# Block attention with normalised probabilities and a moved output projection, and a head projection split by input chunks

## The diff under test

In block attention the probabilities of a block are divided by the sums of their rows on VectorE, half of the heads at a time, before they are transposed. The values become the stationary operand (32 columns of a head) and the transposed probabilities the moving one, with the four heads of a group written to the four groups of 32 PSUM partitions; the result comes out transposed, so that the transposes of the mixed values, and the division after them, go. The output projection of block i-1 is issued between the projections of q and k of block i+2. The order within a turn on each engine is changed, the tokens are normalised three blocks ahead, and the inverse roots of the tokens' variances are taken block by block. In head attention the fill "x" is split by input chunks: its first part is the first chunk for q, k and both token halves, and its second part the other two chunks. The core of the diff:

```diff
+                def divide(n, half):
+                    both = slice(PAIRS[half][0], PAIRS[half][1] + 1)
+                    by_bank = "p (c r) -> p c r"
+                    mine = inv[:].rearrange(by_bank, r=4)[:, :, both]
+                    dve.wait_ge(prob_ready, 2 * n + half + 1)
+                    nc.vector.reciprocal(mine, psum[:].rearrange(by_bank, r=4)[:, :, both]).then_inc(inv_ready, 1)
+                    dve.wait_ge(inv_ready, 2 * n + half + 1)
+                    part = prob[:].rearrange("p (c r) k -> p c r k", r=4)[:, :, both]
+                    nc.vector.tensor_tensor(part, part, mine.unsqueeze(3).to_broadcast([P, CH, 2, P]),
+                                            ALU.mult).then_inc(normed, 1)
...
-                def turn(i, u, project, later):
-                    if later == 2:
-                        low(i + 2)
-                    inverse(i)
-                    if project:
+                    nc.vector.tensor_copy(token_stats[:, blk], tmv[:])
+                    nc.vector.tensor_scalar(tvar[:, blk], tmv[:, 0, 1:2], 1e-5, None, ALU.add).then_inc(token_var, 1)
+                def turn(i, u):
+                    maxima(i)
+                    if exists(i + 3):
+                        norm(i + 3)
+                    if exists(i - 1):
                         add(i - 1)
-                    divide(i)
-                    if project:
+                    for half in range(2):
+                        divide(i, half)
+                    if exists(i + 2):
+                        mean_square(i + 2)
+                    if exists(i + 3):
+                        low(i + 3)
+                    if exists(i + 2):
+                        rotate(i + 2)
+                    if exists(i - 1):
                         statistics(i - 1)
-                    if later:
-                        maxima(i + 1)
-                    if later == 2 and (not isinstance(i, int) or i + 3 < BLOCKS):
-                        norm(i + 3)
-                    if later == 2:
-                        rotate(i + 2)
...
-                    act.wait_ge(pt_psum, n + 1)
                     for q in range(CH):
+                        act.wait_ge(pt_psum, CH * n + q + 1)
...
-                    act.wait_ge(qkt_psum, n + 1)
-                    three(q_t[:], b_ht)
-                    three(k_t[:], b_s[0]).then_inc(qkt_ready, 1)
+                    for w, (dst, src) in enumerate(((k_t, b_s[0]), (q_t, b_s[1]))):
+                        act.wait_ge(qkt_psum, 2 * n + w + 1)
+                        three(dst[:], src).then_inc(qkt_ready, 1)
                 def copy_mixed(n):
-                    act.wait_ge(mt_psum, n + 1)
-                    three(mixed_t[:], b_v).then_inc(mt_ready, 1)
+                    act.wait_ge(av_psum, n + 1)
+                    three(mixed_t[:], b_ht).then_inc(mt_ready, 1)
...
-                def turn(i, u, project, later):
-                    if later == 2:
-                        copy_h(i + 2)
+                def turn(i, u):
+                    if exists(i - 1):
+                        copy_mixed(i - 1)
+                    exponentials(i)
+                    if exists(i + 2):
+                        squares(i + 2)
+                    if exists(i + 3):
+                        copy_h(i + 3)
                     copy_prob(i)
-                    if later:
+                    if exists(i + 1):
                         copy_qk(i + 1)
-                    copy_mixed(i)
-                    if later:
-                        exponentials(i + 1)
-                    if later == 2:
-                        squares(i + 2)
+                    if exists(i + 2):
                         copy_v(i + 2, u)
...
-                def make_qkv(n):
+                def make_qkv(n, between=None):
                     pe.wait_ge(ht_ready, n + 1)
+                    if not known(n) or n:
+                        pe.wait_ge(parts, 2 * n)
                     for w, dst in enumerate((b_q, b_k, b_v)):
-                        if w == 2:
-
-                            pe.wait_ge(mt_ready, n + 1)
+                        if w == 1 and between is not None:
+                            project(between)
+                        if w == 2 and (not known(n) or n):
+                            pe.wait_ge(v_ready, n)
...
-                    for j, head in enumerate(ORDER):
-                        if j % 4 == 0:
-                            pe.wait_ge(pt_ready, CH * n + j // 4 + 1)
-                        d = slice(head * HD, (head + 1) * HD)
-                        last = nc.tensor.matmul(b_s[3][:, d], prob_t[:, j], v[u][:, d], start=True, stop=True)
+                    pe.wait_ge(pt_ready, CH * n + CH)
+                    pe.wait_ge(v_ready, n + 1)
+                    pe.wait_ge(ht_ready, n + 4 if exists(n + 3) else BLOCKS)
+                    if not known(n) or n:
+                        pe.wait_ge(out_done, n)
+                    for head in range(HEADS):
+                        c, r = divmod(head, 4)
+                        last = nc.tensor.matmul(b_ht[HD * r:HD * (r + 1), c * P:(c + 1) * P],
+                                                v[u][:, head * HD:(head + 1) * HD], prob_t[:, ORDER.index(head)],
+                                                start=True, stop=True)
                     last.then_inc(av_psum, 1)
-                def turn_mixed(n):
-                    pe.wait_ge(mixed_ready, n + 1)
-
-                    pe.wait_ge(out_done, n + 1)
-                    three(b_v, mixed).then_inc(mt_psum, 1)
-
-                def project(n, newest_v):
-                    pe.wait_ge(mt_ready, n + 3)
-
-                    pe.wait_ge(v_ready, newest_v + 1)
...
-                def turn(i, u, before, later):
-                    if later == 2:
-                        turn_h(i + 2)
+                def turn(i, u):
+                    if exists(i + 2):
+                        make_qkv(i + 2, between=i - 1 if exists(i - 1) else None)
+                    else:
+                        project(i - 1)
+                    if exists(i + 3):
+                        turn_h(i + 3)
                     turn_prob(i)
-                    if before:
-                        project(i - 1, i + 1 if later else END)
+                    if exists(i + 1):
+                        turn_qk(i + 1)
                     mix(i, u)
-                    if later:
-                        turn_qk(i + 1, last=(later == 1))
-                    if not before:
-                        pe.wait_ge(v_ready, 2)
-                    turn_mixed(i)
-                    if later:
+                    if exists(i + 1):
                         scores(i + 1)
...
-                def project(u, k, w):
-
-                    for ci in range(CH):
-                        for f in range(2):
-                            at = HD * (2 * w + f)
-                            cols = (CH * w + ci) * HD
-                            last = nc.tensor.matmul(b_z[at:at + HD], w_kept[u][:, k, cols:cols + HD],
-                                                    h_t[u][:, ci, f * HALF:(f + 1) * HALF], start=(ci == 0),
-                                                    stop=(ci == CH - 1))
+                def project(u, k, chunks):
+                    for ci in chunks:
+                        for w in range(2):
+                            for f in range(2):
+                                at = HD * (2 * w + f)
+                                cols = (CH * w + ci) * HD
+                                last = nc.tensor.matmul(b_z[at:at + HD], w_kept[u][:, k, cols:cols + HD],
+                                                        h_t[u][:, ci, f * HALF:(f + 1) * HALF], start=(ci == 0),
+                                                        stop=(ci == CH - 1))
...
-                    project(u, k, 0)
+                    project(u, k, range(1))
...
-                        last = project(u, k, 1)
+                        last = project(u, k, range(1, CH))
...
```

More of the change, by code:

```diff
@@ L858, in block_attention @@
         inv = sb(mem, "d_inv", [HEADS])
-        mixed = sb(mem, "d_mixed", [C])
         mixed_t = sb(mem, "d_mixed_t", [CH, P])
@@ L890, in block_attention @@
         inv_ready = sem("d_inv_ready")
+        normed = sem("d_normed")
         pt_psum = sem("d_pt_psum")
@@ L906, in block_attention, with known, exists, turns @@
         END = BLOCKS - 1
-        HALVES = [[4 * c + r for c in range(CH) for r in pair] for pair in ((0, 1), (2, 3))]
+        PAIRS = ((0, 1), (2, 3))
+        HALVES = [[4 * c + r for c in range(CH) for r in pair] for pair in PAIRS]
         ORDER = HALVES[0] + HALVES[1]
[L911 to L919, removed]
+        def known(n):
+            return isinstance(n, int)
+        def exists(n):
+            return not known(n) or 0 <= n < BLOCKS
+        def turns(turn):
+            def run(eng):
+                turn(0, 0)
+                with eng.Fori(0, (BLOCKS - 4) // 2) as j:
```

(105 more changed lines are left out.)

10 lines of the change are left out of this document (3 added, 7 removed).

## What the kernel has to compute

```python
# block attention: 64 blocks of 128 tokens, 12 heads of 32 values
qkv = xb @ w_qkv
q, k, v = jnp.split(qkv, 3, axis=-1)
q, k = (rms(q), rms(k))
q, k, v = (heads(q), heads(k), heads(v))
q = q * cos + _rotate(q) * sin
k = k * cos + _rotate(k) * sin
att = jnp.einsum('bgnqd,bgnkd->bgnqk', q, k) * scale
att = jnp.where(mask, att, -jnp.finfo(att.dtype).max)
att = jax.nn.softmax(att, axis=-1)
y = jnp.einsum('bgnqk,bgnkd->bgnqd', att, v)
y = y @ w_proj            # added to the block's tokens
# head attention: 8 images x 6 kept heads, 1024 tokens each
q = proj(Wq, bq) * m
k = proj(Wk, bk) * m
scores = jnp.einsum('bhqd,bhkd->bhqk', q, k) / jnp.sqrt(jnp.float32(D))
probs = jax.nn.softmax(scores, axis=-1)
```

## Baseline

| What | us |
|---|---|
| time, median of 3 runs (range) | 4144.46 (4140.5 to 4157.84) |
| the profiled execution's own time | 4143.26 |
| its span in the profile | 4141.4 |
| TensorE matmuls busy over the span | 3621.5 |
| VectorE busy over the span | 2639.4 |
| ScalarE busy over the span | 2239.2 |
| GpSimd busy over the span | 1394.0 |
| mean granted TensorE clock, share of full speed | 0.941 |

### One profiled run, no edit

One profiled execution on the slowest core, in us unless ns is written; L12 is line 12 of the kernel. 1 busy time (PEld: TensorE's weight loads), 2 busy tenths in 40 slices (PEclk: granted clock), 3 DMA queues, 4 the chain that ended last, 5 costly groups with the idle time before them and its releaser, 6 DMA issues. The chain is left out here.

```text
span 4141.4 us, 65000 instructions
## 1 busy us (share of the span) xinstructions
PE 3621.5 (87%) x18190; PEld 2114.5 (51%) x18190; DVE 2639.4 (64%) x4975; ACT 2239.2 (54%) x5328; POOL 1394.0 (34%) x1435
## 2 busy tenths in 40 slices
PE   7789999999999993599999999937898889988995
PEld 4344444444444442488778787713344434434442
DVE  4478888888888886454545555415566566666663
ACT  3344444444444443255555555515777776767772
POOL 2144444444444434311111111120043442433536
PEclk9999999999999996699999999958999999999996
DMA  9999998899989973100000000021222322222121
GB/s 359 345 381 332 353 337 326 332 346 345 336 332 343 341 291 100 56 12 13 13 13 11 13 13 13 14 79 36 77 63 57 86 63 57 72 81 59 50 63 39
DMA packets 230565, 647.34 MB, mean 156 GB/s; under 512 B 31142, under 2 KB 127942, under 8 KB 229958
## 3 DMA queue, kind: packets, MB, share of 16 engines
q0 software_dynamic: 82944, 453.02, 29.2%
q1 hardware_dynamic: 147398, 191.91, 15.0%
HBM read 520.21 MB, written 79.18 MB: 145 GB/s over the span
## 5 line engine op out<-in xcount | busy, mean ns | idle before, releaser
L668 PE MATMUL b_acc<-b_sampled,b_w 128*128 128x512 f32 x2592 | 1209.9, 594 | 0.0
L603 DVE SCALAR_TENSOR_TENSOR b_mix<-b_got,b_weight,b_mix 128x384 f32<-128x384 f32 x1728 | 1060.6, 620 | 231.7 <-ACT b_mix L626 140.2
L559 POOL DMA_INDIRECT b_got<-corner_table,b_index x576 | 586.0, 1017 | 775.2 <-DVE b_mix L603 621.4
L1829 DVE TENSOR_REDUCE e_neg_top<-e_next 128x1 f32<-128x1024 f32 x384 | 469.7, 1224 | 323.0 <-PE e_next L2097 293.8
L668 PEld LDWEIGHTS b_acc<-b_sampled,b_w 128*128 128x128 f32 x2592 | 449.2, 191 | 346.8 <-issue 346.8
L635 ACT ACTIVATE b_sampled<-b_tps 128x384 f32<-128x384 f32 x576 | 282.2, 490 | 565.7 <-PE b_tps L686 565.7
L1975 ACT ACTIVATE e_prob<-e_s 128x512 f32<-128x512 f32 x768 | 416.6, 597 | 200.1 <-PE e_s L2109 197.2
L1960 ACT ACTIVATE e_unused<-e_next,e_neg_top 128x1024 bf16<-128x1024 f32 x384 | 428.8, 1117 | 117.9 <-DVE e_neg_top L1829 107.2
L626 ACT ACTIVATE b_mix<-b_got,b_weight 128x384 f32<-128x384 f32 x576 | 354.4, 615 | 160.6 <-ACT b_sampled L635 105.1
L686 PEld LDWEIGHTS b_tps<-ident,b_mix 128*128 128x128 f32 x1728 | 222.8, 141 | 370.9 <-issue 327.3
L1100 ACT ACTIVATE d_prob<-d_back,d_neg_top 128x128 f32<-128x128 f32 x768 | 268.9, 389 | 176.6 <-DVE d_neg_top L1002 176.6
(11 more groups left out here) (199 smaller groups left out, 5100.9 us busy)
## 6 DMA issues: line engine op xcount, KB each, us to landing
corner_table<-y SPq DMA_DIRECT2D x32, 1536.0 KB, 15.1
e_stack<-e_high SPq DMA_DIRECT2D x384, 64.0 KB, 2.0
a_x<-in_x SPq DMA_DIRECT2D x8, 1536.0 KB, 10.5
c_x<-in_x SPq DMA_DIRECT2D x16, 768.0 KB, 4.4
tokens<-y SPq DMA_DIRECT2D x64, 192.0 KB, 1.9
e_tok<-tokens SPq DMA_DIRECT2D x8, 1536.0 KB, 7.0
e_stack<-e_low SPq DMA_DIRECT2D x192, 64.0 KB, 2.0
e_w_t<-tokens SPq DMA_DIRECT2D x8, 1536.0 KB, 7.3
```

The lines of the kernel that those rows point to most:

```text
L559: nc.gpsimd.indirect_dma_start(out=got[t % SLOTS][:], out_offset=None, in_=table[:, :], in_offset=bass.IndirectOffsetOnAxis(ap=index[g][:, ...
L603: ins = nc.vector.scalar_tensor_tensor(dst[:], src[:, q * C:(q + 1) * C], weight[g][:, q, k, i:i + 1], dst[:], ALU.mult, ALU.add)
L668: last = nc.tensor.matmul(acc[g][co][:], w_conv[:, k, ci, co * P:(co + 1) * P], sampled[s % 2][:, ci], start=(k == 0 and ci == 0), stop=(k ...
L1829: nc.vector.reduce_max(neg_top[s % 2][:, t:t + 1], b_next[t % 2][:], AX.X, negate=True).then_inc(top_ready, 1)
```

## Expected

TensorE was taken to bound both block attention and head attention. The terms summed as 4144 - 147 - 100 = 3897 us, taken as 3895 us, with a range of 3840 to 3965 us.

## Timing with the edit

Change in run time: -6.8%.

| | us, median | ratio to before, 95% interval |
|---|---|---|
| before | 4147.8 (4140.5 to 4157.84) | |
| after | 3860.89 (3853.26 to 3878.36) | 0.9317 [0.9287, 0.9346] |

The changed kernel is faster by 287 us. The profiled execution of it took 3876.09 us, with a span of 3874.2 us and a mean granted TensorE clock of 0.923 (before 0.941). The first matmul of head attention starts at 2504.94 us instead of 2740.17 us, so 235 us of the difference between the two profiles' spans (267 us) come from what lies ahead of it and 32 us from head attention.

A forecast was written before the change was run, and what follows sets the result against it.

The forecast's parts named there:

- the two terms of the sum: Block attention gives back 64 x 2.3 = 147 us; head attention 120 us less, counted as 100 us.
- The work removed in block attention: Block attention, TensorE's turn: 14.2 us less 1.8 for mixing and 0.56 for transposes, leaving 11.8 us of work.
- four products running abreast: Block attention's mixing: 24 instructions of 128 columns take about 1.0 us, from eight of 512 taking 1.06 us in head attention.
- I leave TensorE about 1.1 us of waiting: Block attention, each turn: division stands between exponentials and transposes, q, k, v made meanwhile; a turn is then 12.9 us.
- VectorE would carry the division: Block attention: VectorE goes from 8.0 to 9.3 us a turn, still below TensorE.
- nearly all on TensorE's path: Head attention: the 2.5 us saved for each of 48 heads, 120 us, lies nearly all on TensorE's path.
- three groups of four products: Head attention: a head's projection takes about 3.0 us instead of 5.5 us, as four products abreast take 1.06 us.
- ScalarE's exponentials as what would end more waits: Head attention: ScalarE, at 289.32 of 400 us, has exponentials that end more waits, so 100 us are counted of 120.
- rival of a ScalarE that already limits: Head attention's split gives nothing; with block attention's closed loop of 16.5 us a turn, 4227 us; slower by over 0.5%: 0.03.

## Looking back

### Why the prediction came out as it did

The forecast was 3895 us (3840 to 3965), faster, and the kernel took 3861 us. The direction and the range held, but the two terms of the sum missed in opposite directions: 147 us were forecast for block attention and 231 us measured, 100 us for head attention and 43 to 52 us measured (two pairs of kernels, each good to some 14 us). That the sum came within 34 us is in part luck: one term was 84 us too small, the other about 50 us too large.

**The main cause of the outcome** is block attention's turn on TensorE, 11.58 us instead of 15.19 us: 1.8 us less for the mixing of the values, 0.55 us for the transposes that went, 1.0 us of waits that went, and 0.3 us in smaller pieces. With the new block attention alone the kernel took 3913.4 us against 4144.4 us, 231 of the 287 us.

**The work removed in block attention was sized nearly right.** The forecast took 1.8 us off the mixing of the values and 0.56 us for the transposes that go, leaving 11.8 us; TensorE now works 11.58 us a turn. The reason given for the mixing was less than half of the story. The forecast took its 1.0 us from four products running abreast, at the rate of head attention's mixing. With the same products ordered so that neighbours write the same group of partitions, the mixing occupied 1.51 us a turn, against 0.79 us abreast and 2.6 us before. So 0.7 us come from the four abreast and 1.1 us from the swap of operands. Before, 24 loads of 128 columns of probabilities held PEld (the weight loads of TensorE) for 2.97 us. With neighbours in the same group, 24 loads of 32 columns of values held it for 1.32 us; with neighbours in different groups, as in the kernel after, they overlap and hold it for 0.59 us. The Trainium skill, "TensorE: Matmul & The Clock Gate", section "Weight-path perf modes — Fast Weight Load (FWL) and DoubleRow", says that a weight load's time goes with its number of columns; the first two durations agree in direction only, with a ratio of 2.3 where the columns have 4.

**The step that failed in block attention** was "I leave TensorE about 1.1 us of waiting" a turn. The trace shows none: TensorE is busy for 100 of 100 us. Before it waited 0.54 us a turn for the copy of the values and 0.45 us for the copy of the keys, and both are gone. A turn was forecast at 12.9 us and took 11.58 us, 84 us over 64 turns, and this term accounts for 64 x 1.1 = 70 us of them. That VectorE would carry the division was right: the forecast gave it 9.3 us a turn (its terms add up to 9.2), and it is busy for 82.33 of 100 us, 9.5 us a turn, of which 2 x 0.96 us are the division. Which part of the new order removed which wait was not run by itself.

**A term that the forecast did not have:** GpSimd's root over 64 blocks at the end of block attention took 10.56 us with TensorE idle. Block by block, 0.55 us of it is left at the end, and TensorE's gap between the stages fell from 31.7 to 21.8 us. The move of that root was in the diff and looked like bookkeeping.

**The step that failed in head attention** was "nearly all on TensorE's path". The size of the work was right: three groups of four products take 2.96 us against 3.0 us forecast and 5.5 us before, 122 us over 48 heads. With the split alone the kernel took 4101.0 us against 4144.4 us, only 43 us less. The full 2.6 us came back where TensorE never waits, from an image's fifth projection to its sixth (22.9 to 20.3 us); from the third to the fourth, where the wait behind GpSimd's residual rows lies, the time rose from 29.1 to 31.2 us. Over six images, where 91 us of work went, TensorE's waits rose from 102 to 133 us, and the mean granted clock fell from 0.94 to 0.90, which cost an estimated 0.10 x 939 - 0.06 x 959 = 36 us more than before. That adds up to -91 + 31 + 36 = -24 us, and the images took 20 us less. The Trainium skill, "TensorE: Matmul & The Clock Gate", section "Terms", prices reduced-clock time at that time multiplied by one minus the clock's ratio; the trace agrees within the 5 us to which the clock's mean is shown. The forecast had set aside 20 of 120 us for new waits and nothing for the clock; 70 to 79 of 122 us did not come back. It had named ScalarE's exponentials as what would end more waits. Those that make the probabilities ended 1.8 and now 3.6 us of waits over six images. The new waits are ahead of the next head's first scores (11.5 to 30.8 us, for the transfer of the projected head into the stack, 15.2 us, and for the exponentials that only sum the rows, 10.4 us) and for GpSimd's residual rows behind VectorE (none to 15.0 us).

**That a wait costs more than its length is shown in one place.** With GpSimd's multiplication by the last layer norm's gain and its addition of the bias left out, the 2.5 us wait for its residual rows fell to 0.5 us. From an image's third projection to its fourth TensorE then waited 3.6 us instead of 5.1, and the time fell from 30.3 to 27.4 us, at a clock of 0.94 instead of 0.83 in the image looked at; every one of the six light images (26.3 to 28.4 us) is shorter there than every one with all the work (29.0 to 31.2 us). The split was then worth 73 us instead of 52 us between medians, 20 us more and uncertain by as much, but these 20 us are what eight images give in that place. With 42 us of TensorE work added that only repeats itself, the kernel took 30 us more, give or take 16, and its trace has 13 us less of waits over six images; this agrees with the account and does not prove it. The forecast's rival of a ScalarE that already limits is not borne out: ScalarE is busy for 680 of 939 us with the split alone, and stretches without waits became shorter by all of the work removed.

**What stays open:** the waits for the stack's transfer, after which the first head of an image runs at 0.71, were not taken away in any run, so their share is read from the traces and not shown by an experiment. The clock's share rests on one profile of each kernel, against medians for the times; it is seen in every profile (0.93 to 0.94 over six images with the projection in halves, 0.90 to 0.92 with it in chunks). No run held the clock up while the waits stayed.

### What to carry to other kernels

Before choosing which operand of a small matmul is stationary, compare the columns loaded with the columns streamed: a product of 128 x 32 values is cheaper with the 32 columns loaded, and it can then go to four partition groups side by side. When work is taken off the engine that bounds a stage, look at which producer is close behind it; if waits of a few microseconds appear, TensorE's clock can fall to half in what follows, and the removed work pays back only in part. Count operations that stand alone at the seam of two stages as if they were on the critical path, because they are.

### What the runs showed of the hardware that was not expected

- TensorE ran at half clock in a stage that it was busy in for 86% of the time. Its idle gaps ahead of one fall were short: in the kernel after it waited 2.68 us and 1.43 us within 6 us, and the four matmul instructions behind took 2.93 us where they had taken 1.45 us.
- Two executions of identical head attention, in the kernel before and in the one with only block attention changed, took 959.3 and 976.7 us over the same six images, with total waits of 102 and 104 us; the mean granted clock was 0.94 and 0.93. The kernel after and the one with only its mixing reordered took 941.3 and 924.9 us. A difference of some 15 us in a single profile of this stage is therefore no evidence of a change.
- GpSimd's power function took 10.56 us for 64 values a partition and 0.55 us for one.
- Twelve float32 products of 128 columns, with 32 columns stationary, occupied 1.51 us when neighbours shared a group of 32 output partitions and 0.79 us when they rotated through the four groups: a gain of 1.9 times, not four.
- Their weight loads overlapped as well: 24 loads of 32 columns took 1.32 us in the first order and 0.59 us in the second.
